# First FFN sparse: rows scattered to their experts during the first attention, normalisings as scale and offset on ScalarE

## The chip, the cores and the metric

The kernel runs on one core of a Trainium2 chip. The metric is the device time of one execution in microseconds (us); three runs of the kernel before gave 2683.31, 2688.42 and 2694.3. Two kernels of this size are told apart from about 0.5% on.

Engines: PE is TensorE (matmul), with PEld its weight loads and PEldq its sequencer's own instructions; DVE is VectorE, ACT ScalarE, POOL GpSimd and SP SyncE, which here issues most DMAs. L12 is line 12 of the kernel.

## The reference

Input x is 16 sequences of 256 tokens with 256 features, so 4096 tokens, or 32 tiles of 128. Four sublayers follow each other, each added to x after a layer norm without weights:

```python
x = x + lightning_attn(layernorm(x))      # 16 heads of 16, decays over the distance, Wqkv, bqkv, Wout, bout
x = x + ffn0(layernorm(x))                # 32 experts, hidden 96
x = x + grouped_attn(layernorm(x))        # rms norm, rotary, 16 query and 4 key heads of 128
x = x + ffn1(layernorm(x))                # 16 experts, hidden 176, 2 per token, and a shared expert of 352

# ffn0: which experts a token has, and with what weight
probs = softmax(x @ gate_weight.T)
top_vals, top_idx = top_k(probs, 8)
cum = cumsum(top_vals / sum(top_vals))
num_keep = min(sum(cum < 0.8) + 1, 8)
rw = top_vals * (arange(8) < num_keep); rw = rw / sum(rw)
out = sum over the 32 experts of  combine[e] * (silu(x @ g_e.T) * (x @ u_e.T)) @ down_e.T
```

Only the up to 8 experts kept have a weight above zero; a dense FFN computes all 32 and multiplies by the weight.

## The kernel before

Every matmul is made of three products: each operand is split into a high part in a rounded format and a low rest, and high x low, low x high and high x high are summed. So each projection appears three times, and each operand costs a rounding copy (usually ScalarE) and a subtraction (usually VectorE).

The program has five stages, one after another with a barrier between them, each written out by hand per engine, with semaphores between the engines.

*lightning_phase* (16 steps of 2 tiles). TensorE runs a step's scores, weighted outputs and projections for the step after; VectorE multiplies scores by decays (`weigh`, la_weighted, L953), normalises the next step's rows (`normalise`, la_hn, L926), adds the result to x (`add_result`, la_xout, L960) and takes statistics two steps ahead. GpSimd takes one power (the inverse deviation) and adds the output bias (la_xb, L699) per step. SyncE loads x two steps ahead and stores results.

*ffn_phase* (8 steps of 4 tiles, 24 chunks of 128 hidden units each). All 32 experts are computed as one FFN with 3072 hidden units: per chunk twelve gate and up matmuls of 512 columns, then twelve of 256 for the down projection. Routing of the next step (statistics, logits, softmax, the eight largest, running shares; L412 to L479) is put between the chunks. Beside it SyncE clears the table rows_by_expert that the second FFN's scatter fills, in eight pieces of 9472 KB (L2451), two of them ahead of the loop.

*grouped_phase* (16 steps of 2 tiles) is the second attention. x is loaded from memory; the second FFN's routing runs inside it, one step late, and GpSimd scatters each row to its two experts' places in rows_by_expert (L1224, 4 indirect transfers a step).

*run_experts* (80 blocks of 128 rows of one expert). Per block SyncE reads the first row from a table and loads 128 rows (L1919), TensorE reads the expert's number (L1993, a `value_load`), does gate and up (L1959), turns the next rows (L1948) and the hidden units (L1968) and projects down (L1979); ScalarE and VectorE copy and gate. Matmul operands of the expert stand at an address computed from its number, so register instructions of TensorE's sequencer stand between the matmuls. *fetch_back* gathers each token's two results with indirect transfers (L2245) and adds the shared expert.

SyncE's queue, GpSimd's queue and TensorE's program are each strictly in the order written. A DMA is issued when SyncE comes to it; SyncE waits there for nothing but the semaphores that are named.

## Time and profile before

| what | us |
|---|---|
| median of three runs | 2688.42 |
| profiled execution, its own time | 2690.73 |
| its span | 2689.1 |
| first lightning result written | 48.5 |
| dense FFN's first load | 292.27 |
| grouped attention's first load | 1197.52 |

TensorE is busy 2396.3 us (89% of the span), VectorE 1857.1 (69%), ScalarE 1236.0 (46%), GpSimd 309.3 (12%); the mean clock granted to TensorE was 0.963.

How to read the rows: a timeline row has its start, its length, engine, line, operation, what it writes and reads, and in brackets how long the engine sat idle before it and what ended that ("issue" means that nothing the profile shows was waited for). Where a row ends in x2, it stands for two instructions, and the length goes from the start of the first to the end of the last. A row of one line has the shortest, median and longest duration in ns, then the start of the first and of the last. A windows row has the window, its length, and busy time with instruction counts of PE, PEld, DVE, ACT and POOL, then clock, DMA share and GB/s.

### The profile page before, as it was taken

To read this page: it belongs to the slowest core of one execution; us is meant where nothing else is said; L and a number is where in the kernel's file an instruction comes from. 1 tells how busy PE (TensorE), PEld (TensorE's weight loads), DVE (VectorE), ACT (ScalarE), POOL (GpSimd) and SP (SyncE) were. 2 spreads that over 40 slices of the span, in tenths; PEclk is the share of its full clock that TensorE was granted. 3 is DMA by queue.
4 is the path that set the end of the run, shared out by engine and by line. 5 is a ranking of instruction groups with operands and counts; after the bars stand their busy time and mean duration, and the time that the engine had idled before them with its cause. 6 is when DMAs were issued, how large, how long until landed. Compare 5 with 4: busy or idle time off the path is not lost. (4 is left out here: it accounts for less than half of the span.)

```text
span 2689.1 us, 51961 instructions
## 1 busy us (share of the span) xinstructions
PE 2396.3 (89%) x16848; PEld 2116.9 (79%) x16848; DVE 1857.1 (69%) x4774; ACT 1236.0 (46%) x3455; POOL 309.3 (12%) x393
## 2 busy tenths in 40 slices
PE   6999499999999999977988988898888889659988
PEld 5777388888888888866887878787888788559977
DVE  5777656656656566547777777777777787586656
ACT  3222333333333333326666666666666666634422
POOL 3111200000000000000011111111101111140054
PEclk9999699999999999998999999999999999879989
DMA  5100613042240440013000000000000000233354
GB/s 196 35 32 24 256 58 147 15 162 78 84 162 2 160 159 5 17 60 138 9 21 22 21 22 21 22 21 22 21 22 21 22 21 17 54 105 116 120 178 145
DMA packets 90027, 188.77 MB, mean 70 GB/s; under 512 B 9403, under 2 KB 31291, under 8 KB 88891
## 3 DMA queue, kind: packets, MB, share of 16 engines
q1 hardware_dynamic: 82323, 164.30, 17.3%
q0 software_dynamic: 7424, 20.98, 2.3%
q8 instruction: 146, 2.39, 0.4%
q14 instruction: 134, 1.10, 0.1%
HBM read 67.81 MB, written 117.44 MB: 69 GB/s over the span
## 5 line engine op out<-in xcount | busy, mean ns | idle before, releaser
L358 ACT CAST f_h_high<-f_gated 128x256 fp32r<-128x256 f32 x384 | 142.9, 408 | 416.8 <-DVE f_gated L530 416.8
L513 DVE TENSOR_TENSOR f_gated<-f_silu,bank 128x512 f32<-128x512 f32 x193 | 132.8, 688 | 288.9 <-PE bank L265 246.6
L1599 ACT ACTIVATE ga_probs<-bank,ga_bias 128x128 f32<-128x128 f32 (+1 forms) x512 | 215.6, 435 | 232.8 <-DVE ga_bias L1738 232.4
L1461 PE MATMUL bank<-ga_kr,ga_q 128*128 128x128 f32 (+1 forms) x1024 | 211.5, 330 | 18.0 <-issue 12.9
L307 PE MATMUL bank<-down_low,f_h_high 128*128 128x256 f32 x768 | 218.7, 285 | 5.2 <-DVE f_h_low L536 5.2
L307 PE MATMUL bank<-f_down_high,f_h_low 128*128 128x256 f32 x768 | 216.1, 281 | 0.0
L307 PE MATMUL bank<-f_down_high,f_h_high 128*128 128x256 f32 x768 | 215.9, 281 | 0.0
L1607 ACT ACTIVATE ga_probs<-ga_probs,ga_rinv 128x128 f32<-128x128 f32 (+1 forms) x512 | 208.6, 469 | 0.0
L1362 DVE TENSOR_TENSOR ga_by_sin<-ga_raw,sin_q 64x512 f32<-64x512 f32 x256 | 175.7, 686 | 8.0
L345 ACT ACTIVATE f_silu<-bank 128x512 f32<-128x512 f32 x193 | 115.2, 597 | 138.3 <-PE bank L265 138.1
L1472 PE MATMUL bank<-ident,ga_probs 128*128 128x128 f32 x768 | 131.1, 280 | 44.9 <-ACT ga_probs L1607 44.7
L536 DVE TENSOR_TENSOR f_h_low<-f_gated,f_h_high 128x256 fp32r<-128x256 f32 x384 | 146.5, 423 | 26.4
L265 PE MATMUL bank<-f_hT_low,f_gate_high 128*128 128x512 f32 x386 | 155.5, 403 | 8.9 <-issue 4.5
L307 PEld LDWEIGHTS bank<-down_low,f_h_high 128*128 128x128 f32 x768 | 145.7, 190 | 15.0 <-DVE f_h_low L536 7.6
L1444 PE MATMUL bank<-ga_hT_low,ga_wq_high 128*128 128x256 f32 x512 | 155.9, 304 | 1.4 <-DVE wq_low L1707 1.4
L1484 PE MATMUL bank<-ga_probsT,ga_v 128*128 128x256 f32 x512 | 156.5, 388 | 0.0
L265 PE MATMUL bank<-f_hT_high,gate_low 128*128 128x512 f32 x386 | 156.4, 405 | 0.0
L265 PE MATMUL bank<-f_hT_high,up_low 128*128 128x512 f32 x386 | 154.0, 399 | 0.0
L953 DVE TENSOR_TENSOR la_weighted<-bank,la_decay 128x384 f32<-128x384 f32 x256 | 126.0, 550 | 40.1 <-PE bank L789 39.6
L530 DVE TENSOR_TENSOR f_gated<-f_gated,f_by_unit 128x256 f32<-128x256 f32 x384 | 146.1, 422 | 10.9 <-issue 4.4
L265 PE MATMUL bank<-f_hT_high,f_gate_high 128*128 128x512 f32 x386 | 153.0, 396 | 0.0
L1461 PEld LDWEIGHTS bank<-ga_kr,ga_q 128*128 128x128 f32 x1024 | 135.6, 193 | 21.8 <-issue 14.3
(338 smaller groups left out, 7336.1 us busy)
## 6 DMA issues: line engine op xcount, KB each, us to landing
rows_by_expert<-zeros SPq DMA_DIRECT2D x8, 9472.0 KB, 28.8
ex_xb<-rows_by_expert SPq DMA_DIRECT2D x80, 128.0 KB, 2.0
results_by_expert<-ex_y SPq DMA_DIRECT2D x80, 128.0 KB, 1.7
gu<-in_gu SPq DMA_DIRECT2D x1, 5632.0 KB, 25.1
f_xin<-x_after SPq DMA_DIRECT2D x9, 512.0 KB, 4.8
la_xin<-in_x SPq DMA_DIRECT2D x16, 256.0 KB, 2.7
x_after<-la_xout SPq DMA_DIRECT2D x16, 256.0 KB, 2.0
x_after<-f_rows SPq DMA_DIRECT2D x8, 512.0 KB, 3.2
```

Of the source, the lines that this page charges most:

```text
L265: last = nc.tensor.matmul(banks_of[r][0:m], wt[a][:, k, j * P:j * P + m], hT[c][:, b, k, :], start=((k, a, c) == products[0]), stop=((k, a ...
L307: last = nc.tensor.matmul(y_banks[k // 2][:, (k % 2) * C:(k % 2 + 1) * C], h[a][0:m, r, k * P:(k + 1) * P], down[c][0:m, j, :], start=(j = ...
L358: nc.scalar.copy(h[0][0:m, r, at], gated[0:m, r, at]).then_inc(high_h_ready, 1)
L513: nc.vector.tensor_tensor(gated[0:m, r], silu[0:m, r], up_banks[r][0:m], ALU.mult).then_inc(gated_ready, 1)
L530: nc.vector.tensor_tensor(gated[0:m, r, at], gated[0:m, r, at], by_unit[0:m, u, at], ALU.mult).then_inc(whole_ready, 1)
L536: nc.vector.tensor_tensor(h[1][0:m, r, at], gated[0:m, r, at], h[0][0:m, r, at], ALU.subtract).then_inc(h_ready, 1)
L1362: return eng.tensor_tensor(by_sin[to, r], raw[frm, r], w[f"sin_{side}"][frm].unsqueeze(1).to_broadcast([half, 2, TOK]), ALU.mult)
L1444: last = nc.tensor.matmul(bank[:, c * TOK:(c + 1) * TOK], wt[a][:, k, ch * HD:(ch + 1) * HD], hT[b][:, k, :], start=((k, a, b) == products ...
L1461: nc.tensor.matmul(s[:, c0:c0 + keys], qh[:, tile * P:(tile + 1) * P], kv[:, 0:keys], start=(tile == 0), stop=False, skip_group_check=True)
L1484: nc.tensor.matmul(out, v[:, 0, cols], probsT[:, hd % 2, 0:TOK], start=True, stop=False)
L1599: last = nc.scalar.activation(probs[:, r, c], s[:, c], ACT.Exp, bias=bias[:, r, tile:tile + 1], accum_out=rsum[:, r, tile:tile + 1])
L1607: last = nc.scalar.activation(probs[:, r, cols], probs[:, r, cols], ACT.Identity, scale=rinv[:, r, tile:tile + 1])
```

## The change

The dense FFN goes. A new class `FirstRouting` holds its routing, `first_experts` its blocks.

1. *In the lightning attention*, a step also routes the rows of the step before it: statistics of the result, normalising on ScalarE as an activation with scale and offset, transposes, twelve logits matmuls, softmax, the eight largest, running shares, ranks by matmul, and the places of the eight slots. GpSimd scatters each tile's rows of 1152 bytes (256 features and the 32 weights) eight times, once per slot, 16 transfers a step, two steps late. A slot that isn't kept goes to a spare row. The attention's own normalising goes from VectorE to ScalarE too, so GpSimd makes an offset beside the inverse deviation, four small instructions instead of two.
2. *The clears* of rows_by_expert move from the dense FFN to the lightning attention: two behind the load of step 2, one in each round of the loop.
3. *first_experts* runs 288 blocks of 128 rows (32 x 8 + 32, a constant), written out, not looped. Before them come the last step's routing, the last 32 scatters, a pad of zeros behind each expert's rows, the table of blocks, and the splitting of weights. GpSimd reads the expert's number too and copies the column of weights that belongs to it.
4. *grouped_phase* no longer loads x alone: GpSimd gathers eight results per token (16 indirect transfers a step, most of them accumulating) and adds two sums. Three steps are fetched ahead.
5. *run_experts* loads its gate and up weights at its start, in four pieces; before they were loaded early in grouped_phase.

TensorE's program in a steady block of the second FFN, before (names: table holds the experts, ex_ are the blocks' tiles; TENSOR_LOAD is the read of the number, ISA and REGISTER_ALU are address arithmetic or waits):

```order
L1979 ISA [waits ex_y_ready,ex_h_ready]
L1979 MATMUL bank<-down_low,ex_h_high 128x256
L1979 REGISTER_ALU
L1979 MATMUL bank<-ex_down_high,ex_h_low 128x256
L1979 MATMUL bank<-ex_down_high,ex_h_high 128x256
L1979 ISA
L1979 MATMUL bank<-down_low,ex_h_high 128x256
L1979 REGISTER_ALU
L1979 MATMUL bank<-ex_down_high,ex_h_low 128x256
L1979 MATMUL bank<-ex_down_high,ex_h_high 128x256
L1993 TENSOR_LOAD table
L1993 ISA x2
```
and in a block of the new first FFN (fe_ are its tiles, rf_hT the turned rows):

```order
L458 MATMUL bank<-ident,fe_xb 128x128 [waits fe_hT_ready,fe_x_loaded_2]
L458 MATMUL bank<-ident,fe_xb 128x128
L477 MATMUL bank<-ident,fe_gated 96x128 [waits fe_h_ready,fe_gated_ready]
L486 ISA [waits fe_y_ready_0,fe_down_split,fe_h_ready]
L486 MATMUL bank<-down_low,fe_h_high 128x256
L486 REGISTER_ALU
L486 MATMUL bank<-fe_down_high,fe_h_low 128x256
L486 MATMUL bank<-fe_down_high,fe_h_high 128x256
L505 TENSOR_LOAD fe_table
L505 ISA x2
L469 ISA [waits fe_gated_ready,fe_gu_split,fe_hT_ready]
L469 MATMUL bank<-gu_low,rf_hT_high 128x192
```
One down projection stands where there were two, each with its pair of address instructions; the read and the waits are the same.

GpSimd's loop of the lightning attention before (la_xb is x with the bias, la_rstd the inverse deviation):

```order
L698 ISA [waits la_result_ready]
L699 TENSOR_TENSOR la_xb<-la_xin,bout 128x512 [waits la_x_loaded_0]
L691 REGISTER_ALU
L693 TENSOR_SCALAR la_veps<-la_mv 128x2 [waits la_var_ready]
L695 TENSOR_TENSOR la_rstd<-la_veps,minus_half 128x2 [waits la_pool_chain]
```
and now (rf_ is the routing's, each `x7` seven more scatters):

```order
L850 TENSOR_TENSOR la_xb<-la_xin,bout 128x512 [waits la_x_loaded_1]
L163 ISA
L164 REGISTER_ALU [waits rf_scattered]
L166 TENSOR_SCALAR rf_veps<-rf_mv 128x2 [waits rf_var_ready]
L167 ISA
L168 TENSOR_TENSOR rf_rstd<-rf_veps,minus_half 128x2 [waits rf_pool_chain]
L169 REGISTER_ALU
L170 TENSOR_TENSOR rf_offset<-rf_mv,rf_rstd 128x2 [waits rf_pool_chain]
L171 REGISTER_ALU
L173 TENSOR_SCALAR rf_offset<-rf_offset 128x2 [waits rf_pool_chain]
L325 DMA first_rows_by_expert<-rf_rows,rf_idx 168064x288 [waits rf_idx_ready]
L325 DMA first_rows_by_expert<-rf_rows,rf_idx 168064x288 x7
```
The routing's inverse deviation and eight scatters came between the bias and the attention's own inverse deviation; eight more stand behind that.

SyncE's queue in the lightning attention, first loads and loop, before:

```order
L2443 DMA down<-in_down 128x6144
L661 DMA la_xin<-in_x 128x512 [waits la_xb_ready,la_hn_ready]
L679 UNCONDITIONAL_BRANCH
L679 ISA
L661 ISA [waits la_xb_ready,la_hn_ready]
L661 DMA la_xin<-in_x 128x512
L671 ISA [waits la_result_ready]
L671 DMA x_after<-la_xout 128x512
L661 ISA [waits la_xb_ready,la_hn_ready]
L661 DMA la_xin<-in_x 128x512
```
and now (x_first is the attention's result, zeros the clear's source):

```order
L2748 DMA down<-in_down 96x8192
L804 DMA la_xin<-in_x 128x512 [waits la_xb_ready,la_hn_ready]
L2740 DMA rows_by_expert<-zeros 128x37x512 x2
L824 UNCONDITIONAL_BRANCH
L824 ISA
L804 ISA [waits la_xb_ready,la_hn_ready]
L804 DMA la_xin<-in_x 128x512
L814 ISA [waits la_result_ready]
L814 DMA x_after<-x_first 128x512
```
Two clears stand between the load of step 2 and all that follows it, the load of step 3 and the first store included.

The core of the diff (the removed routing of the dense FFN, the new tables, the blocks' copies on ScalarE and VectorE and the other loops are left out):

```diff
 ZEROS = 2 * C
+BLOCKS0 = NT * K0 + E0
+REGION0 = NT * P + P
+ROWS0 = E0 * REGION0 + P
...
-                for u in range(2):
-                    t = 2 * i + u
-                    for j in range(NCH):
-                        f, r = t * NCH + j, (u * NCH + j) % 2
-                        m = min(P, hidden - j * P)
-                        if j < NCH - 1:
...
-
-                            for n, (a, c) in enumerate(HALVES):
-                                last = nc.tensor.matmul(y_banks[k // 2][:, (k % 2) * C:(k % 2 + 1) * C],
-                                                        h[a][0:m, r, k * P:(k + 1) * P], down[c][0:m, j, :],
-                                                        start=(j == 0 and k % 2 == 0 and n == 0), stop=(j == NCH - 1),
-                                                        skip_group_check=True)
-                        last.then_inc(h_used, 1)
-
...
+        pool.sem_inc(self.apart, 1)
+        nc.gpsimd.tensor_scalar(self.veps[:], self.mv[:, :, 1], LN_EPS, None, ALU.add).then_inc(self.pool_chain, 1)
+        pool.wait_ge(self.pool_chain, 3 * n + 1)
+        nc.gpsimd.tensor_tensor(self.rstd[:], self.veps[:], self.w["minus_half"][:, 0:self.T], ALU.pow).then_inc(self.pool_chain, 1)
+        pool.wait_ge(self.pool_chain, 3 * n + 2)
+        nc.gpsimd.tensor_tensor(self.offset[:], self.mv[:, :, 0], self.rstd[:], ALU.mult).then_inc(self.pool_chain, 1)
+        pool.wait_ge(self.pool_chain, 3 * n + 3)
+        pool.sem_inc(self.apart, 1)
+        nc.gpsimd.tensor_scalar(self.offset[:], self.offset[:], -1.0, None, ALU.mult).then_inc(self.rstd_ready, 1)
+
+    def normalise(self, act, n, b, x):
+        act.wait_ge(self.rstd_ready, n + 1)
+        for k in range(self.T):
+            self.nc.scalar.activation(self.rows[:, b, k, 0:C], x[:, k], ACT.Identity, bias=self.offset[:, k:k + 1],
+                                      scale=self.rstd[:, k:k + 1]).then_inc(self.rows_ready, 1)
+
...
+    def scatter(self, pool, n, b, k, by_expert):
+        pool.wait_ge(self.idx_ready, n + 1)
+        pool.sem_inc(self.apart, 1)
+        for s in range(K0):
+            self.nc.gpsimd.indirect_dma_start(
+                out=by_expert[:, :], out_offset=bass.IndirectOffsetOnAxis(ap=self.idx[:, b, k, s:s + 1], axis=0),
+                in_=self.rows[:, b, k], in_offset=None).then_inc(self.scattered, 16)
...
+        def load(b):
+            row = sp.value_load(table[0:1, 0, b:b + 1], min_val=0, max_val=E0 * REGION0)
+            if b >= RING:
+                sp.wait_ge(tr_ready, b - RING + 1)
+                sp.wait_ge(weight_ready, b - RING + 1)
+            sp.dma_start(xb[:, b % RING], rows_by_expert[bass.ds(row, P), :]).then_inc(loaded[b % RING], 16)
+
+        def store(b):
+            sp.wait_ge(y_ready[b % 2], b // 2 + 1)
+            sp.dma_start(results_by_expert[(b + 1) * P:(b + 2) * P, :], y[:, b % RING]).then_inc(y_stored[b % RING], 16)
+
...
+        sp.wait_ge(ends_ready, 1)
+        for e in range(E0):
+            row = sp.value_load(end_rows[0:1, e:e + 1], min_val=0, max_val=E0 * REGION0 - P)
+            sp.dma_start(rows_by_expert[bass.ds(row, P), :], zeros[:, 0:WIDTH]).then_inc(padded, 16)
+        sp.wait_ge(table_ready, 1)
+        sp.wait_ge(padded, 16 * E0)
+        sp.wait_ge(routing.scattered, 16 * K0 * NT)
+        for b in range(BLOCKS0):
+            load(b)
+            if b >= LAG:
+                store(b - LAG)
...
+        for b in range(BLOCKS0):
+            e = pool.value_load(table[0:1, 1, b:b + 1], min_val=0, max_val=E0 - 1)
+            pool.wait_ge(loaded[b % RING], 16 * (b // RING + 1))
+            if b >= WEIGHTS:
+                pool.wait_ge(gated_ready, b - WEIGHTS + 1)
+            nc.gpsimd.tensor_copy(weight[:, b % WEIGHTS:b % WEIGHTS + 1], xb[:, b % RING, bass.ds(e + C, 1)]).then_inc(weight_ready, 1)
...
+        for i in range(BLOCKS0 + 2):
+            if i < BLOCKS0:
+                experts[i] = pe.value_load(table[0:1, 1, i:i + 1], min_val=0, max_val=E0 - 1)
+                gate_up(i, experts[i])
+            if i + 2 < BLOCKS0:
+                transpose_x(i + 2)
+            if 1 <= i <= BLOCKS0:
+                transpose_h(i - 1)
+            if i >= 2:
+                project_down(i - 2, experts.pop(i - 2))
...
+        def gate(b):
+            dve.wait_ge(silu_ready, b + 1)
+            dve.wait_ge(weight_ready, b + 1)
+            if b >= 2:
+                dve.wait_ge(h_whole_ready, b - 1)
+            nc.vector.scalar_tensor_tensor(gated[:, b % 2], silu[:, b % 2], weight[:, b % WEIGHTS:b % WEIGHTS + 1],
+                                           gu_banks[b % 2][:, I0:GU0], ALU.mult, ALU.mult).then_inc(gated_ready, 1)
...
             load_behind(0, 2, 0)
+            clear(sp, 0)
+            clear(sp, 1)
             with sp.Fori(0, (STEPS - 4) // 2) as i:
                 for u in range(2):
                     load_behind(2 * i + u + 1, 2 * i + u + 3, 1 - u)
                     store(2 * i + u, u)
+                clear(sp, i + 2)
...
+            def step(t, u, loads, adds=True, look=True):
+                if adds:
+                    pool.wait_ge(result_ready, t + 1)
+                    add_bias(1 - u, loads)
+                if not isinstance(t, int) or t >= 1:
+                    routing.inverse_deviation(pool, t - 1, reused=not isinstance(t, int) or t >= 3)
+                if not isinstance(t, int) or t >= 2:
+                    routing.scatter(pool, t - 2, u, 0, rows_by_expert)
                 if look:
                     inverse_deviation(t + 2)
+                if not isinstance(t, int) or t >= 2:
+                    routing.scatter(pool, t - 2, u, 1, rows_by_expert)
 
             pool.wait_ge(weights_loaded, weights_value)
...
+                        pe.wait_ge(k_ready[0], PAR * (t + 2))
+                    else:
+                        pe.wait_ge(routing.ranks_read, t - 1)
+                    routing.transposes(pe, t - 1, 1 - u, proj_banks[0])
                 outputs(t, u, 3)
+                if not first:
+                    if more:
+                        pe.wait_ge(k_ready[1], PAR * (t + 2))
+                    routing.logits(pe, t - 1, proj_banks[1])
                 if more:
                     project_v(t, 1 - u)
                     scores(t + 1, 1 - u, 0, 0)
                     scores(t + 1, 1 - u, 0, 1)
+                if not first:
+                    routing.ranks(pe, t - 1, proj_banks[0])
 
...
             def step(t, u, loads, first=False, more=True, look=True):
 
                 weigh(t, 0, range(GROUPS), first)
-                if more:
-                    normalise(t + 1, 1 - u)
                 if not first:
                     add_result(t - 1, 1 - u, filled(t, OUT))
+                if not isinstance(t, int) or t >= 2:
+                    routing.place(dve, t - 2, u, proj_banks[0])
+                if not first:
+                    dve.wait_ge(result_ready, t + 1)
+                    routing.statistics(dve, t - 1, xout[:, 1 - u])
                 weigh(t, 1, range(2), first)
                 if more:
                     low_hT(t + 1)
                 weigh(t, 1, range(2, GROUPS), first)
                 weigh(t, 2, range(GROUPS), first)
                 weigh(t, 3, range(GROUPS), first)
+                if not first:
+                    routing.low(dve, t - 1, proj_banks[0])
                 if look:
                     statistics(t + 2, u, loads)
                 dve.wait_ge(high_o_ready, t + 1)
                 low_of(oT[1], o_banks[u], oT[0]).then_inc(o_copied, 1)
+                if not first:
+                    routing.shift(dve, t - 1, proj_banks[1])
                 if more:
                     copy_v(t, 1 - u)
+                if not first:
+                    routing.divide(dve, t - 1)
+                    routing.running_shares(dve)
+                    routing.keep_by_share(dve)
+                    routing.choose(dve, t - 1, 1 - u)
 
             nc.vector.memset(vz[:], 0.0).then_inc(zeros_ready, 1)
...
+            def gather(step, rounds):
+
+                for r in rounds:
+                    for half in range(2):
+                        for k in range(T):
+                            if r > 0:
+                                pool.wait_ge(gathered[half][k], 16 * (K0 // 2 * step + r))
+                            pool.sem_inc(apart, 1)
+                            s = 2 * r + half
+                            op = {} if half == 1 and r == 0 else {"compute_op": ALU.add}
+                            nc.gpsimd.indirect_dma_start(
+                                out=sums[half][:, k], out_offset=None, in_=results_by_expert[:, :],
+                                in_offset=bass.IndirectOffsetOnAxis(ap=places_now[:, k, s:s + 1], axis=0),
...
+            for n, loaded in enumerate(gu_loaded):
+                at = slice(n * E1 // 4, (n + 1) * E1 // 4)
+                sp.dma_start(wn["gu"][:, at], a["gu1"][:, at]).then_inc(loaded, 16)
...
-            def clear(sp, step):
-                sp.dma_start(parts[bass.ds(step * each, each)].rearrange("n p r -> p n r"),
-                             zeros[:].unsqueeze(1).to_broadcast([P, each, ZEROS])).then_inc(zeroed, 16)
```

## Rows read from the trace of the kernel before

**Rows 1.** busy time of each engine by window (columns in the first line)
```profile
core 0: us, PE busy (x) PEld busy (x) DVE busy (x) ACT busy (x) POOL busy (x), PEclk, DMA share, GB/s
100.00:260.00 160.00, 150.46 (x1765) 118.77 (x1761) 117.49 (x265) 40.01 (x80) 20.78 (x29) 1.00 0.09 30
292.00:352.00 60.00, 29.59 (x126) 24.70 (x127) 44.27 (x90) 24.88 (x24) 17.05 (x6) 0.63 0.91 342
400.00:1180.00 780.00, 772.63 (x4460) 676.87 (x4459) 476.14 (x1307) 266.10 (x572) 8.82 (x14) 0.99 0.23 85
...
2480.00:2540.00 60.00, 60.00 (x453) 59.45 (x452) 38.35 (x115) 24.07 (x84) 0.00 (x0) 1.00 0.39 124
```

**Rows 2.** SyncE's queue: first loads of two stages (start, us, line, form)
```profile
292.27 0.82 SPq L71 DMA_DIRECT2D f_xin<-x_after  x2
...
1197.52 0.82 SPq L71 DMA_DIRECT2D ga_xin<-x_after  x2
```

**Rows 3.** VectorE's addition of the attention's result (ns min/median/max)
```profile
L960 DVE TENSOR_TENSOR la_xout<-bank,la_xb x16: 681/684/692, 48.5 to 289.0; 128x512 f32<-128x512 f32 x16
```

**Rows 4.** TensorE's reads of a block's expert, window 2480 to 2500
```profile
L1993 PEldq TENSOR_LOAD <-table x9: 295/298/301, 2481.1 to 2498.1; - x9
```

**Rows 5.** the same line, window 2387 to 2391
```profile
L1993 PEldq TENSOR_LOAD <-table x2: 297/300/303, 2388.7 to 2390.7; - x2
```

**Rows 6.** TensorE's timeline at the block that follows
```profile
2389.52 0.42 PE L1959 MATMUL bank<-gu_low,ex_hT_high 128*128 x1 [0.25 <-issue]
```

**Rows 7.** TensorE's timeline, two down projections of a steady block
```profile
2500.61 0.28 PE L1979 MATMUL bank<-ex_down_high,ex_h_low 88*128 x1
2500.73 0.28 PE L1979 MATMUL bank<-ex_down_high,ex_h_high 88*128 x1
```

**Rows 8.** SyncE's issue of the blocks' loads, window 2364 to 2369
```profile
L1919 SPq DMA_DIRECT2D ex_xb<-rows_by_expert x4: 333/338/343, 2364.9 to 2368.2; - x4
```

**Rows 9.** GpSimd's timeline in a grouped step
```profile
1645.74 0.97 POOL L1224 DMA_INDIRECT rows_by_expert<-ro_rows,ro_idx  x1 [0.30 <-issue]
...
1654.70 0.72 POOL L1089 TENSOR_TENSOR ro_rstd<-ro_veps,minus_half 128x2 f32<-128x2 f32 x1
```

**Rows 10.** VectorE's timeline in a lightning step
```profile
195.16 0.73 DVE L926 TENSOR_SCALAR la_hn<-la_xin,la_mv,la_rstd 128x256 f32<-128x256 f32 x2
...
198.25 0.69 DVE L939 TENSOR_TENSOR la_hT_low<-bank,la_hT_high 128x512 fp32r<-128x512 f32 x1 [0.83 <-ACT la_hT_high L855]
...
206.07 0.74 DVE L915 BATCH_NORM_STATS2 la_stats<-la_xin 128x6 f32<-128x256 f32 x2
```

**Rows 11.** VectorE's routing in the dense FFN (timeline)
```profile
511.29 0.18 DVE L424 TENSOR_REDUCE f_tsum<-f_top 128x4 f32<-128x32 f32 x1
...
513.02 0.17 DVE L435 TENSOR_TENSOR f_cum<-f_cum 128x16 f32<-128x16 f32 x1
...
515.68 0.17 DVE L442 TENSOR_SCALAR f_active<-f_cum 128x28 f32<-128x28 f32 x1
...
516.74 0.18 DVE L452 RECIPROCAL f_rsum<-f_tsum 128x4 f32<-128x4 f32 x1
```

**Rows 12.** GpSimd's addition of the output bias
```profile
L699 POOL TENSOR_TENSOR la_xb<-la_xin,bout x16: 1272/1276/1278, 34.3 to 261.7; 128x512 f32<-128x512 f32 x16
```

**Rows 13.** DMA issues: form, count, KB each, median us to landing
```profile
rows_by_expert<-zeros SPq DMA_DIRECT2D x8, 9472.0 KB, 28.8
...
la_xin<-in_x SPq DMA_DIRECT2D x16, 256.0 KB, 2.7
...
router<-in_router SPq DMA_DIRECT2D x1, 32.0 KB, 18.1
```

**Rows 14.** GpSimd's gathers at the program's end
```profile
L2245 POOL DMA_INDIRECT fb_fetched<-results_by_expert,result_at x64: 945/949/1345, 2564.8 to 2667.0; - x64
...
DMA to landing us min/median/max: 2.7/3.0/6.1
```

**Rows 15.** VectorE's first statistics of the grouped attention
```profile
1205.44 0.75 DVE L1679 BATCH_NORM_STATS2 ga_stats<-ga_xin 128x6 f32<-128x256 f32 x2 [11.21 <-DMA masked<-in_masked]
```

1198 lines of the change are left out of this document (689 added, 509 removed).

## Prediction

> **What bounds the kernel now.** I read the busy times by window first, because the change touches stages with different limits [rows 1]. In the lightning attention TensorE is busy 150.46 of 160 us and VectorE 117.49, so the array sets the pace and VectorE has some 27% of slack. In the dense first FFN the array is busy 772.63 of 780 us at clock 0.99: every matmul taken away there is time. In the second FFN's blocks the array's records cover all 60 us. Then the stage borders: the dense FFN begins at 292.27 and the grouped attention at 1197.52 [rows 2], so the FFN takes 905 us. The lightning attention writes its 16 results from 48.5 to 289.0 [rows 3], 240.5 / 15 = 16.0 us a step. What the page calls the chain that ended last shows only the end of the program, which isn't touched.
>
> **Dense against sparse.** The dense FFN does all 32 experts for every token. The new one does 8 slots of 32, in 288 blocks of 128 rows; their number is a constant of the program (32 x 8 + 32), whatever the router keeps. The question is what one block costs. The nearest thing in the trace is the second FFN's block, built the same way. Its reads of the expert's number start at 2481.1 and, nine of them later, at 2498.1 [rows 4]: 17.0 / 8 = 2.13 us a block. That could be the array or TensorE's sequencer. Two things speak for the sequencer. At the start of the stage, where the array went idle, two reads still stand 2388.7 to 2390.7 = 2.0 us apart [rows 5], and there the array sat idle for 0.25 us before the block's first gate matmul with "issue" as the reason, so nothing but the sequencer held it [rows 6]. The new block has the same read, the same gate addresses and as many waits, but one pair of computed addresses fewer (one down projection for two). If read, four waits and four pairs make up 2.0 to 2.1 us, a pair weighs some 0.24 by my estimate: about 1.83. The array itself needs less: 12 matmuls, none wider than 256 columns, and two of those start 2500.61 and 2500.73, 0.12 us apart [rows 7]: 12 x 0.12 = 1.44 at most. SP issues a load with its read in 1.10 us (three spacings from 2364.9 to 2368.2, [rows 8]); with the store's 0.33 that is 1.45. So the period lies between 1.45 (array and SP) and 2.13 (as now). I take 1.9, nearest to the row in which the array was not the limit, with a little for waits that don't meet. 288 x 1.9 = 547 us.
>
> GpSimd takes part in every block with two things that no row of before shows there: its own read of the expert's number, and a copy of one column at a computed address. From below the two are worth nothing (hidden, if under 1.9 us); from above I use the dearest GpSimd step nearby, one indirect transfer with its gap (1.27, [rows 9]) for each: 2.5 us. I take them as hidden, since the small GpSimd instructions I can see are shorter (a power of two columns takes 0.72, [rows 9]); the upper end is the rival below. [...] No run here shows GpSimd's read.
>
> **The blocks' start.** Before block 0, the last step's routing runs alone: statistics, the power on GpSimd, transposes, logits and the 41 small VectorE instructions counted below, some 17 us by their durations, with the first piece of the weights split in between; I estimate 24 us. Then SP writes one pad per expert, each behind a read: 32 x 1.10 [rows 8] = 35 us, and 2 us to land; only then comes the first load. Beside it GpSimd issues the last 32 scatters (32 x 1.27 = 41 us, done at about 47), and the table is there at about 36. So the pads end last: 24 + 35 + 2 + 2 for the load = about 63. With 4 us of drain the stage is 63 + 547 + 5 = 615 instead of 905: **-290 us**.
>
> **Lightning attention: three loads at once.** VectorE loses the normalising (0.73 us at 195.16) and keeps the rest. It gains per step: statistics of the result (0.74 for two and two short ones, 1.1 together), the low half of the transposed rows (0.69), both as in [rows 10], and 41 small instructions (2 shift, 5 divide, 10 shares, 7 keep, 8 choose, 9 place). The dense FFN runs the same kind: ten of them from 511.29 to 513.19, seven from 515.68 to 516.92 [rows 11], 3.14 / 17 = 0.185 us each, so 7.6. That is 9.4 more and 0.7 less. VectorE's 117.49 us over 160 are 11.7 a step [rows 1], now 20.5. It had 4.3 us of idle a step; some of it remains, as the matmuls in between still wait for it and it for them, and the chain shift, exp on ScalarE, divide adds a hop. I put 6 us on it: 26.5 a step, and TensorE, with 15 to 17 us of work, waits for VectorE at the step's end, for the ranks. GpSimd gains 16 scatters a step: 16 x 1.27 = 20.3, the bias addition stays (1.28, [rows 12]), and two chains of four small instructions (0.72 for the power, about 1.75 each) make 25.1. GpSimd is nearly as late as VectorE, so the step cannot be shorter than 25. I take 26.5 instead of 16.0, bounds 25 and 31. The upper bound is VectorE's 20.5 with 2.5 times the old idle.
>
> One thing more, at the beginning. SP issues two clears of 9472 KB each behind load 2, and load 3 and the store of step 0 behind these. One clear takes 28.8 us to land [rows 13], of which I take 25 as transfer. In the same table the router's 32 KB, issued behind the weights, took 18.1 us, and the 256 KB of x, issued alone, 2.7: a transfer waits for those issued ahead of it on SP's queue. The clears begin when the first step's rows are normalised, some 5 us ahead of result 0 at 48.5 [rows 3], so load 3 lands at about 43.5 + 50 + 2 = 95; VectorE would have been ready for it one step and a bit after result 0, at about 66: a stall of 29 us, once. In the loop one clear falls on two steps (25 of 53 us, with scatters and loads about 40 of 53), which I take as hidden. [...]
>
> Result 1 then comes at about 64.5 + 29 + 13 = 107 (the routing's half step beside it), and result 15 at 107 + 14 x 26.5 = 478 instead of 289: **+190 us**. Some of what the clears cost in the dense FFN is gone from there, but they were hidden behind the array.
>
> **Grouped attention.** x is no longer loaded but gathered: 16 indirect transfers with accumulation a step. At the start nothing covers them: 16 x 1.26 + 3.0 to land ([rows 14] for a gather's 0.95 and its landing, with the 0.30 of [rows 9] between) + 1.3 for the join, and 3 for the first. First statistics come at about 28 us after the stage begins instead of 1205.44 - 1197.52 = 7.9 [rows 2, 15]: **+20 us**. Later 20 of about 67 us on GpSimd's side are free. If accumulating transfers took twice as long (unseen in before), 40 of 67 would still be hidden, and the start would cost 20 more. The gate and up weights of the second FFN now load at its start: between 0 and 25 us (their landing in one piece now), but in four pieces beside a prologue that waits for routing anyway: **+2 us**.
>
> **Sum.** 2690.7 (the profiled execution; its span is 2689.1) + 190 - 290 + 20 + 2 = 2613; that execution lies 2.3 above the median 2688.4, so 2610.
>
> **Rivals.**
> *Blocks at the pace of array and SP.* 1.45 instead of 1.9 x 288 = -130: 2480. For it: the array's records are gapless in [rows 1], so the sequencer may run well ahead of it. Against it: [rows 6].
> *A slower kernel: GpSimd sets the block's period.* Its read and its column copy stand in one line with the load's landing, and VectorE's gating waits for the copied weight, so does SP's next load. At 2.5 us a block: 288 x 0.6 = +173: 2783. It decides from (2688 - 2610) / 288 = 0.27 above 1.9, that is from 2.17 us on; slower by 0.5% from 2.22. For it: no row shows this GpSimd read. Against it: the 0.72 of the power, a longer instruction than a copy of one column.
> *The lightning step is longer: the array falls to its lower clock level.* Idle at every step's end, it may be granted less. [...] Some 5 us a step: 15 x 5 = +72: 2682. [...]
> [...]
>
> **Numbers.** Forecast 0.45, array pace 0.20, early load 0.08, lower clock 0.13, GpSimd pace 0.14. Within 0.5% (2675 to 2702), which is about what a measurement of this kernel tells from no change, lies most of the lower clock's case (0.09); the rest of it is faster. Faster 0.77, same 0.09, slower 0.14. The range takes in the array's pace and goes on to a block of 2.2 us or a step of 32: 2480 to 2710.
>
> **What would show it.** Result 15 at 478 (470 to 490); 26 to 27 us a step, VectorE busy 20 of them, GpSimd 25; a gap of about 29 us before statistics 3; block reads on TensorE 1.9 us apart with "issue" as the reason of the idle array; 63 us from the last result to the first load's landing; statistics of the grouped attention 28 us after its start. Wrong would be: reads 1.45 or over 2.17 apart, or idle time on VectorE in blocks that ends with GpSimd's weight.

## The result: slower, and where the time went

The changed kernel takes 2752.65 us (median of 4 runs, 2749.38 to 2760.38) against 2688.17 us of the kernel before on the same chip: ratio 1.0243 [1.0213, 1.0273]. The forecast was 2610 with a range up to 2710, so both the sign and the range were wrong. The profiled execution took 2752.31 us, its span is 2750.6. Cut at the same places as in the prediction, the spans compare so (before, 2689.1; after, 2750.6):

| stretch | before | after | difference | forecast |
|---|---|---|---|---|
| start to result 15 of the lightning attention | 289.0 | 523.8 | +234.8 | +190 |
| from there to the first command of the grouped attention | 908.5 | 686.9 | -221.6 | -290 |
| from there to its first statistics | 7.9 | 43.1 | +35.2 | +20 |
| from there to the second FFN's start | 1132.3 | 1140.0 | +7.7 | 0 |
| from there to its first block's load | 27.2 | 38.3 | +11.1 | +2 |
| the rest | 324.2 | 318.6 | -5.6 | 0 |
| sum | | | +61.6 | -78 |

Two terms carry the error, 45 us in the lightning attention and 68 us in the sparse FFN; the two later starts add 24.

**The lightning attention.** VectorE's addition of the attention's result, over all 16 steps and then in the window from 50 to 112 us (ns min/median/max, first and last start in us), answers to [rows 3]:

```profile
L1148 DVE TENSOR_TENSOR x_first<-bank,la_xb x16: 678/692/693, 58.4 to 523.8; 128x512 f32<-128x512 f32 x16
L1148 DVE TENSOR_TENSOR x_first<-bank,la_xb x2: 678/686/693, 58.4 to 108.7; 128x512 f32<-128x512 f32 x2
```

Result 1 comes at 108.7 (forecast 107), result 15 at 523.8 (forecast 478). So the stall at the beginning is as forecast, and the 14 steps after it take 415.1 / 14 = 29.65 us instead of 26.5. SyncE's queue shows the stall: the two clears hold the queue for 22.68 us while they are issued, and load 3 behind them for another 23.85 (start, us, line, form); over the stage the issue of such a load takes 0.73 us by the median. So SyncE does wait for more than the named semaphores, other than the section on the kernel before has it. VectorE waits for that load:

```profile
40.76 22.68 SPq L2740 DMA_DIRECT2D rows_by_expert<-zeros  x2
63.88 23.85 SPq L804 DMA_DIRECT2D la_xin<-in_x  x1
```
```profile
98.03 0.75 DVE L1109 BATCH_NORM_STATS2 la_stats<-la_xin 128x6 f32<-128x256 f32 x2 [26.77 <-DMA la_xin<-in_x]
```

What the prediction kept as a rival of 13% is in the busy times by window, which answer to [rows 1] and have its columns:

```profile
200.00:400.00 200.00, 152.90 (x1332) 119.67 (x1332) 129.77 (x452) 45.28 (x94) 124.33 (x159) 0.73 0.69 250
...
328.00:336.00 8.00, 8.00 (x47) 6.21 (x45) 3.01 (x7) 1.81 (x4) 2.44 (x5) 0.50 0.46 157
...
338.00:344.00 6.00, 4.91 (x61) 3.92 (x60) 4.48 (x12) 1.98 (x4) 4.48 (x6) 1.00 0.25 98
344.00:348.00 4.00, 3.11 (x26) 2.47 (x24) 2.18 (x12) 0.27 (x2) 3.22 (x6) 0.55 0.28 111
...
604.00:1200.00 596.00, 482.04 (x3414) 422.27 (x3415) 341.08 (x1029) 261.82 (x997) 57.14 (x286) 0.95 0.44 134
```

Before, the granted clock was 1.00 in the lightning attention; now it is 0.73, and within one step it goes from 0.50 to 1.00 and back. TensorE's timeline shows what that does to matmuls of one line and shape, 128 x 256, and two of the array's waits (start, us, line, tiles, idle time ahead):

```profile
329.54 0.41 PE L904 MATMUL bank<-la_hT_high,wqk_low 128*128 128x256 f32 x1
329.75 0.41 PE L904 MATMUL bank<-la_hT_high,la_wqk_high 128*128 128x256 f32 x1
...
338.95 0.28 PE L904 MATMUL bank<-la_hT_high,wqk_low 128*128 128x256 f32 x1
339.07 0.28 PE L904 MATMUL bank<-la_hT_high,la_wqk_high 128*128 128x256 f32 x1
...
342.07 0.25 PE L204 MATMUL bank<-router_low,rf_hT_high 128*128 128x32 f32 x1 [1.09 <-issue]
351.19 0.23 PE L286 MATMUL bank<-rf_chosen_bf,earlier 128*128 128x64 bf16 x1 [4.07 <-DVE rf_chosen_bf L274]
```

They start 0.21 us apart at the lower level and 0.12 apart at the full one. The level doesn't fall behind the step's longest wait alone: in 344 to 348 us it was 0.55, with the array still busy 3.11 of the 4 us, behind the wait of 1.09 and ahead of that of 4.07 for the ranks' input. In the stretch at 0.50, and up to its end, VectorE waits for the array:

```profile
333.70 1.02 DVE L1141 TENSOR_TENSOR la_weighted<-bank,la_decay 128x384 f32<-128x384 f32 x2 [3.71 <-PE bank L953]
338.12 1.95 DVE L1141 TENSOR_TENSOR la_weighted<-bank,la_decay 128x384 f32<-128x384 f32 x4 [3.40 <-PE bank L953]
```

From 112 to 440 us VectorE's idle time ahead of these products, until the array's bank came, is 55.8 us in 22 waits. The other three rows are the same view of experiments 3 (clock up), 5 (clears gone, clock low) and 4 (both): what nearly doubles these waits is the clock and not the clears.

```profile
  PE bank L953: 55.8, 22
  PE bank L953: 29.8, 23
  PE bank L955: 62.2, 22
  PE bank L955: 31.6, 24
```

And GpSimd has waits of its own. Ahead of the routing's inverse deviation it waits until the scatters of the step before have landed, since these read the rows that are to be written anew (idle time of its engine, times):

```profile
  DMA first_rows_by_expert<-rf_rows,rf_idx: 40.9, 10
```

**The sparse FFN.** TensorE's reads of a block's expert, all 288, and then of two windows (696 to 756, 800 to 1000 us), answer to [rows 4]:

```profile
L505 PEldq TENSOR_LOAD <-fe_table x288: 295/306/579, 604.0 to 1203.4; - x144
L505 PEldq TENSOR_LOAD <-fe_table x22: 297/302/543, 695.6 to 751.5; - x22
L505 PEldq TENSOR_LOAD <-fe_table x103: 295/306/554, 800.0 to 998.9; - x103
```

The mean spacing is 599.4 / 287 = 2.09 us, in the second window 198.9 / 102 = 1.95, in the first 55.9 / 21 = 2.66. The median over all spacings is 1.93, and 95% of them are 1.83 (the estimate for the sequencer) or longer. The first window lies where VectorE works out the results' places, in eight pieces, of which this is one instruction:

```profile
L665 DVE TENSOR_TENSOR fe_scratch<-first_slot,slots x8: 1210/1212/1212, 705.2 to 785.8; 128x1024 f32<-128x1024 f32 x8
```

GpSimd, the slower-side rival, isn't what the blocks wait for: its read takes 288 ns and its copy 185 by the median, and it sits idle until a block's rows land.

```profile
L445 POOLq TENSOR_LOAD <-fe_table x288: 282/288/517, 573.3 to 1198.7; - x144
...
L449 POOL COPY fe_weight<-fe_xb x287: 183/185/1185, 604.1 to 1201.2; 128x1 f32 x144
...
  DMA fe_xb<-first_rows_by_expert: 486.0, 252
```

The address work of TensorE's sequencer has rows of its own in the traces: where the orders of the two blocks have ISA and REGISTER_ALU ahead of the matmuls, these are FUSED_REGOPS and ALU_OP. They are shown for the down projection before, for gate and up now (800 to 1000 us), and behind a read now:

```profile
L1979 PEldq FUSED_REGOPS  x160: 46/46/46, 2388.2 to 2559.9; - x160
L1979 PEldq ALU_OP  x160: 32/32/32, 2388.3 to 2560.0; - x160
...
L469 PEldq FUSED_REGOPS  x206: 46/46/46, 800.8 to 999.9; - x103
L469 PEldq ALU_OP  x205: 32/32/32, 800.9 to 999.8; - x103
...
L505 PEldq FUSED_REGOPS  x288: 151/151/165, 604.6 to 1203.9; - x144
```

Before, that is two pairs for each of the 80 reads (L1993) in the down projection and two in gate and up (160 at L1959); now, for 288 reads, it is two in gate and up (576) and one in the down projection (288 at L486). The transposes, with no computed operand (L1948 and L1968, L458 and L477), have none. The waits that stand alone are EVENT_SEMAPHORE, 51 ns each where the blocks of 800 to 1000 us wait (L456, L466, L476, L484). From the start of one pair to that of the next in the same projection lie 0.24 us by the median, at L1959 and L1979 before and at L469 now, as the prediction estimated for a pair.

Between result 15 and the first block's load lie 77.0 us, with some 2.2 more to its landing; the forecast had 63 to the landing. The wait of VectorE at the stages' border (us in total, times, longest), now and before, and GpSimd's last scatter ahead of it:

```profile
DVE fe_y L675 <- PEq L727: 12.1, 1, 12.1
DVE f_probs L490 <- PEq L584: 2.5, 1, 2.5
526.17 0.96 POOL L325 DMA_INDIRECT first_rows_by_expert<-rf_rows,rf_idx  x1 [0.30 <-issue]
```

The routing from its statistics (536.7) to SyncE's first pad (561.6) takes 25 us and the pads 37 (to 598.3), near the forecast (24 and 35). What is longer is the border of the two stages: VectorE is idle for 12.1 us until line 727, the stage's end, lets go; at the same border before, that wait was 2.5 us. GpSimd has issued its last scatter by 527.1, and VectorE goes on at 536.6. That distance hardly moves: the last routing's statistics begin 10.5 or 10.6 us after that scatter's issue begins in the changed kernel and in every experiment on it except 6, with the clears beside it or without them. In 6, where four additions of 1.28 us stand behind the scatter, it is 15.8. So the border waits for GpSimd's end.

**The two later starts.** The grouped attention's gathers on GpSimd and VectorE's first statistics, which answer to [rows 14, 15]:

```profile
L1649 POOL DMA_INDIRECT ga_even_sum<-first_results_by_expert,ga_places_now x128: 1528/1572/5699, 1214.3 to 2228.3; - x128
L1649 POOL DMA_INDIRECT ga_odd_sum<-first_results_by_expert,ga_places_now x128: 967/1540/2063, 1218.1 to 2232.1; - x128
1253.78 0.75 DVE L1960 BATCH_NORM_STATS2 ga_stats<-ga_xin 128x6 f32<-128x256 f32 x2 [46.37 <-POOL ga_xin L1660]
```

A gather that accumulates is issued in 1.54 to 1.57 us, not 0.95. At the second FFN's start GpSimd has made its last issue by 2417.8 and goes on 14.38 us later; before, the same gap was 4.66 (second row). What it waits for are its last four scatters: their time to landing, now and before, is in the third and fourth rows. Ahead of them SyncE has issued the gate and up weights, which before were loaded in an earlier stage (last row); the first block's load is issued at 2432.0.

```profile
2432.19 8.02 POOL L2213 TENSOR_TENSOR gu_low<-gu,ex_gu_high 128x704 fp32r<-128x704 f32 x4 [14.38 <-issue]
2364.67 7.89 POOL L1932 TENSOR_TENSOR gu_low<-gu,ex_gu_high 128x704 fp32r<-128x704 f32 x4 [4.66 <-DMA rows_by_expert<-ro_rows,ro_idx]
DMA to landing us min/median/max: 6.7/15.5/16.1
DMA to landing us min/median/max: 5.9/6.2/6.7
2393.74 1.84 SPq L2803 DMA_DIRECT2D gu<-in_gu  x4
```

### The profile page after: what moved, and what is told of

It is laid out like the page before. It is cut to its first block and busy times, and to the rows that moved or that the text cites. A ratio compares the mean times of both kernels' runs of the same rounds, so it can differ in the third digit from the quotient of the medians.

```text
span 2750.6 us, 58419 instructions
## 1 busy us (share of the span) xinstructions
PE 2136.8 (78%) x15684; PEld 1881.3 (68%) x15684; DVE 1809.4 (66%) x5087; ACT 1251.0 (45%) x3929; POOL 1065.1 (39%) x1301
## 5 line engine op out<-in xcount | busy, mean ns | idle before, releaser
L325 POOL DMA_INDIRECT first_rows_by_expert<-rf_rows,rf_idx x256 | 264.4, 1033 | 87.8 <-issue 87.8
L469 PE MATMUL bank<-gu_low,rf_hT_high 128*128 x576 | 184.2, 320 | 90.6 <-DVE fe_gated L580 48.9
L580 DVE SCALAR_TENSOR_TENSOR fe_gated<-fe_silu,fe_weight,bank 128x96 f32<-128x96 f32 x288 | 90.2, 313 | 235.2 <-ACT fe_silu L524 234.1
L1649 POOL DMA_INDIRECT ga_even_sum<-first_results_by_expert,ga_places_now x128 | 218.3, 1705 | 63.7 <-issue 43.3
L469 PEld LDWEIGHTS bank<-gu_low,rf_hT_high 128*128 128x128 f32 x576 | 114.8, 199 | 143.5 <-issue 143.3
L1649 POOL DMA_INDIRECT ga_odd_sum<-first_results_by_expert,ga_places_now x128 | 186.6, 1458 | 39.0 <-issue 37.5
L469 PE MATMUL bank<-fe_gu_high,rf_hT_low 128*128 x576 | 165.3, 287 | 0.0
L469 PE MATMUL bank<-fe_gu_high,rf_hT_high 128*128 x576 | 164.0, 285 | 0.0
L1777 PE MATMUL bank<-wo_low,ga_attn_high 128*128 128x256 f32 x512 | 147.3, 288 | 2.7 <-DVE ga_attn_low L1983 1.8
L1725 PE MATMUL bank<-ga_hT_high,wq_low 128*128 128x256 f32 x512 | 146.7, 286 | 0.0
## 6 DMA issues: line engine op xcount, KB each, us to landing
rows_by_expert<-zeros SPq DMA_DIRECT2D x8, 9472.0 KB, 35.2
gu<-in_gu SPq DMA_DIRECT2D x4, 1408.0 KB, 10.6
```

The source lines that it names most:

```text
L325: self.nc.gpsimd.indirect_dma_start(out=by_expert[:, :], out_offset=bass.IndirectOffsetOnAxis(ap=self.idx[:, b, k, s:s + 1], axis=0), in_= ...
L469: last = nc.tensor.matmul(gu_banks[b % 2][:, 0:GU0], hT[a][:, b % 2, k, :], gu[c][:, bass.ds(e, 1), k, :], start=((k, a, c) == products[0] ...
L1649: nc.gpsimd.indirect_dma_start(out=sums[half][:, k], out_offset=None, in_=results_by_expert[:, :], in_offset=bass.IndirectOffsetOnAxis(ap= ...
L1725: last = nc.tensor.matmul(bank[:, c * TOK:(c + 1) * TOK], wt[a][:, k, ch * HD:(ch + 1) * HD], hT[b][:, k, :], start=((k, a, b) == products ...
L1777: last = nc.tensor.matmul(bank[:, j * C:(j + 1) * C], attn[a][:, hd // 2 % HELD, at:at + P], wo[b][:, hd, :], start=((hd, a, b) == sums[0] ...
```

## The experiments

The ratios are to the kernel before, timed beside each run: 2692.47 us for 1, 2, 10 and 11, 2688.16 to 2689.36 for the others; so totals of the two groups that lie within 5 us of each other aren't told apart. Unless said otherwise each is the changed kernel with one edit; "step" is the mean of the 14 steps after result 1, as above (29.65), "block" the mean spacing of TensorE's 288 reads (2.09).

**1. The clears moved.** The clears of the second FFN's table go from the lightning steps into the sparse blocks, on SyncE's queue.

```diff
-            clear(sp, 0)
-            clear(sp, 1)
-                clear(sp, i + 2)
+            if b % 2 == 0:
+                clear(sp, b // 2)      # 148 pieces of 512 KB, beside the blocks
```


> The eight clears are taken out of the lightning attention and issued in 148 pieces of 512 KB beside the 288 blocks. Theory B (the clears' traffic delays the scatters' landing, for which GpSimd waits 4.7 to 6.0 us a step, and the loads): the stall at the start goes (29 us) and the step falls from 29.6 to about 27.5, result 15 at about 465 instead of 523.8, total about 2695. Theory A (the array's low clock sets the step): only the stall goes, result 15 at 495, total 2723. Blocks stay at 1.93 if the DMA engines have room, else they lose what the start won.


Measured: 2824.59 us, 1.0504 [1.0482, 1.0527]. Result 1 comes at 83.0 instead of 108.7, so the stall was the clears'. GpSimd no longer waits for scatters, only for the statistics:

```profile
  DVE rf_mv L157: 39.6, 15
```
Yet the step is (498.8 - 83.0) / 14 = 29.7, no shorter, at clock 0.74. The clears alone aren't what made the steps long. The blocks went to 2.37 us, +80 over the 288: the move loses more than it gains.

**2. The array kept busy, once a step.** 36 transposes of a constant into a bank that is free then, ahead of the ranks.

```diff
+                    for _ in range(36):
+                        nc.tensor.transpose(proj_banks[0][:, 0:P], w["ident"][:], w["ident"][:])
                     routing.ranks(pe, t - 1, proj_banks[0])
```


> TensorE does 36 transposes of a constant into a free bank while it would wait for the ranks at the end of each lightning step; nothing else changes. Theory A: the granted clock of the lightning attention rises from 0.73-0.77 to over 0.95, some 40 matmuls of 256 columns a step take 0.12 instead of 0.21 us, 3 us a step, result 15 at about 480, total 2752 - 42 = 2710. Theory B or C (DMA traffic, or VectorE's and GpSimd's own work, set the step): clock up, step unchanged at 29.6, total 2752 or a little more.


Measured: 2752.81 us, 1.0232 [1.0214, 1.025]; step (512.4 - 108.3) / 14 = 28.9, clock 0.79 between 200 and 440 us. The clock still fell behind the step's second idle time (placing and statistics on VectorE; in one step the array waits 1.45 us there, until 317.15, and 318 to 327 us are at 0.50). Too weak a test of the clock, so:

**3. The array kept busy, twice a step.** As 2, and 18 transposes more, behind the transposes of the normalised rows, once the bank that they write is free.

```diff
+                    pe.wait_ge(k_ready[1], PAR * (t + 1))
+                    if not isinstance(t, int) or t >= 2:
+                        pe.wait_ge(routing.shifted_ready, t - 1)
+                    for _ in range(18):
+                        nc.tensor.transpose(proj_banks[1][:, 0:P], w["ident"][:], w["ident"][:])
```


> As the filler run, with 18 more transposes of a constant where TensorE waits 2 us for VectorE's place and statistics, behind the turning of the next rows. Theory A (the array's low level sets the step, and after the first filler it still fell behind that second gap): clock over 0.95 through the step, VectorE's two waits of 3.7 and 3.4 us become 1.5 to 2, step 26 us instead of 28.9 to 30.4, result 15 at about 475, total 2752 - 48 = 2704. Theory C (VectorE's and GpSimd's own work sets the step): clock up, step 29 to 30 as it was, total 2750.


Measured: 2737.22 us, 1.0182 [1.0165, 1.0199]. The clock is up (0.94, below), the step is (513.3 - 109.0) / 14 = 28.9. With nearly the full clock it is 0.75 us shorter, not the 3 us that would bring it to the forecast's 26.5, and GpSimd still waits for scatters, 42.8 us in 12 waits:

```profile
200.00:440.00 240.00, 209.40 (x2094) 177.32 (x2096) 160.88 (x583) 54.34 (x113) 159.42 (x202) 0.94 0.71 258
```

**4. Both at once.** The fillers of 3, and the clears beside the blocks (on GpSimd's queue, since SyncE's is the blocks').

```diff
+            if b % 2 == 0:
+                clear(pool, b // 2)
```


> Both fillers of the run before, and the clears out of the lightning attention: GpSimd's queue issues them in 148 pieces of 512 KB beside the blocks. With the clock up, what was left of the step's irregularity (34.6, 36.0 and 32.2 us in single steps) is put down to the clears. Theory A and B together: steps of 26 to 27 us, no stall at the start (result 1 at 83), result 15 at 83 + 14 x 26.3 = 451; GpSimd waits for VectorE's statistics and not for its scatters. Theory C alone: steps 29, result 15 at 487. Blocks as in the run that tells the clears on GpSimd's queue by themselves.


Measured: 2759.15 us, 1.0271 [1.0249, 1.0293]. The lightning attention is now what the prediction worked out: the additions of the result (all, and 50 to 100 us), the window from 200 to 440 us, and GpSimd's waits.

```profile
L1157 DVE TENSOR_TENSOR x_first<-bank,la_xb x16: 677/678/692, 59.4 to 455.8; 128x512 f32<-128x512 f32 x16
L1157 DVE TENSOR_TENSOR x_first<-bank,la_xb x2: 678/678/678, 59.4 to 84.7; 128x512 f32<-128x512 f32 x2
```
```profile
200.00:440.00 240.00, 219.87 (x2265) 185.65 (x2265) 178.25 (x636) 57.25 (x119) 172.43 (x219) 0.96 0.28 105
```
```profile
  DVE rf_mv L157: 20.0, 6
  DMA first_rows_by_expert<-rf_rows,rf_idx: 6.9, 9
```
Result 1 was at 84.7, so the step is (455.8 - 84.7) / 14 = 26.5. Each cause alone gave at most 0.8 us a step (2 and 3; the clears, moved by themselves in 1 and 5, nothing), both together 3.1: where one is taken away the other is late in its place. The gain of 68 us up to result 15 went into the blocks (2.34).

**5. The clears' queue.** The clears on GpSimd's queue as in 4, no fillers.


> Only the clears: out of the lightning attention, in 148 pieces beside the blocks, issued by GpSimd's queue instead of SyncE's. In SyncE's queue they made a block 2.37 us instead of 2.09. If that was the queue (block loads behind a piece), blocks come back to 2.0 to 2.1 and the total is 2752 - 25 = 2727; if it was the engines' bandwidth or the memory, blocks stay at 2.3 to 2.4, total about 2810.


Measured: 2814.8 us, 1.047 [1.0452, 1.0488]; step (506.7 - 82.7) / 14 = 30.3, block 2.375. As slow as on SyncE's queue (2.37): it isn't the queue that costs the blocks but the traffic, with the DMA engines' share at 0.68 instead of 0.44 from 700 to 1100 us. The granted clock there was 0.86 instead of 0.95; whether it fell because the blocks came later or is a cause of it, no run separates. A part of it can be seen at the sequencer, whose reads of the expert get longer (median 306 ns in the changed kernel):

```profile
L510 PEldq TENSOR_LOAD <-fe_table x288: 295/410/1160, 585.9 to 1267.3; - x144
```

**6. More work on GpSimd.** Four more additions of 128 x 512 a step.

```diff
+                    for k in range(4):
...
+                        nc.gpsimd.tensor_tensor(extra[:], w["bout"][:].unsqueeze(1).to_broadcast([P, T, C]),
+                                                w["bv"][:].unsqueeze(1).to_broadcast([P, T, C]), ALU.add).then_inc(extra_done, 1)
```


> GpSimd does four more additions of 128x512 (1.28 us each, some 5.4 us with their waits) behind the second half of the scatters of every lightning step from step 2 on; nothing else changes. If GpSimd's queue sets the step, it grows by about 5 us, result 15 at about 590, total 2820. If VectorE and TensorE set it and GpSimd has 2 to 4 us to spare, it grows by 1 to 3 us, total 2770 to 2790.


Measured: 2809.14 us, 1.0444 [1.0426, 1.0461]; step (577.7 - 109.5) / 14 = 33.4, +3.8 for some 5.1 of added work (1.28 each, [rows 12]). GpSimd had little more than 1 us to spare at most, since a part of the 3.8 can be the clock's, which fell from 0.73 to 0.68 (200 to 440 us).

**7. Less work on VectorE.** Running shares and threshold left out of the steps, so all 8 experts of a token are kept there.

```diff
                     routing.divide(dve, t - 1)
-                    routing.running_shares(dve)
-                    routing.keep_by_share(dve)
+                    routing.skip_shares(dve)
```


> The running shares and the threshold are left out of the routing of steps 0 to 14 (all eight largest are kept): 17 small VectorE instructions become 3, about 2.7 us less at the end of a lightning step, where TensorE waits for the ranks. Theory C (VectorE's work sets the step): step 27 us, result 15 at 486, total 2715. Theory A: the same or more, since the array's idle gap shrinks by as much. GpSimd: nothing, total 2752.


Measured: 2733.92 us, 1.0165 [1.0148, 1.0182]; step (499.5 - 107.0) / 14 = 28.0, -1.6 for 2.7 us taken from VectorE. The clock rose to 0.82 with it (200 to 440 us), so not all of it is VectorE's own time.

**8. The same on the unhindered step.** 7 and 4 together, with 12 fillers for 36.


> Fillers (12 and 18), clears out of the lightning attention, and the running shares and threshold left out (17 small VectorE instructions become 3, 2.7 us). What sets the 26.5 us that are left at full clock: if VectorE's work, the step falls to 24; if GpSimd's 25.1 us with its waits, it stays at 26 to 26.5.


Measured: 2751.7 us, 1.0232 [1.0214, 1.025]; step (441.5 - 82.9) / 14 = 25.6, -0.9 for the same 2.7, at clock 0.90 against 0.96 in 4 (200 to 440 us). So 26.5 isn't VectorE's chain alone; GpSimd's 25.1 of forecast work is next.

**9. Normalising on ScalarE alone.** The kernel before, with only the lightning attention's normalising moved.

```diff
-                    nc.vector.tensor_scalar(hn[:, k], xin[:, b, k], mv[:, k, 0:1], rstd[:, k:k + 1],
-                                            ALU.subtract, ALU.mult).then_inc(hn_ready, 1)
+                    nc.scalar.activation(hn[:, k], xin[:, b, k], ACT.Identity, bias=offset[:, k:k + 1],
+                                         scale=rstd[:, k:k + 1]).then_inc(hn_ready, 1)
```


> The kernel before with one part of the change alone: the lightning attention's normalising as scale and offset on ScalarE (and GpSimd's two more small instructions). Since TensorE is busy 150 of 160 us there, VectorE's 0.7 us a step were not on the path: 2690, within 0.3% of before. If VectorE's order was on the path, up to 16 x 0.7 = 11 us faster; if ScalarE's wait for GpSimd's offset comes into the path, up to 10 us slower.


Measured: 2687.45 us, 0.9994 [0.9984, 1.0003], result 15 at 288.2 (289.0 before). That part of the change costs and gives nothing.

**10. The results' places early.** All eight pieces ahead of block 0 rather than between the blocks.


> The eight pieces of find_results go from between the blocks (every fourth from block 48 on) to before the first block, where VectorE waits for the pads. If they are what stretches those blocks (spacings of 5.1 us), the reads there fall to 1.93 and the blocks' stage is 30 us shorter, total about 2722. If the stretch has another cause, nothing changes or the start becomes later by up to 29 us, total 2752 to 2781.


Measured: 2743.73 us, 1.0196 [1.0174, 1.0218]. Blocks 48 to 95 went from 2.58 to 1.95 (-30 us), blocks 0 to 47 from 2.03 to 2.35 (+15), as the pieces now hold VectorE until 620, while the first load comes at 600 as before; in all -9 (-13 by the ratios). The pieces' 30 us are shown.

**11. Gathers that don't accumulate.** Each gather writes over the sum. Of the two sums each keeps its last result alone, so six of a token's eight results are lost, and x with them.

```diff
-op = {} if half == 1 and r == 0 else {"compute_op": ALU.add}
+op = {}
```


> The gathers of the grouped attention write instead of accumulating, so seven of eight results of a token are left out of its sum. If the accumulation is what makes a gather last 1.57 us instead of 0.95, the first statistics of the grouped attention come at about 29 us after its start instead of 43.1, and the step falls from 68.4 to 67.7: 25 us in all. If the many gathers themselves (packets, waits per round) cost it, both stay.


Measured: 2778.23 us, 1.0321 [1.0289, 1.0353]. The issue falls back to 0.95 to 0.98 us, so the accumulation is what makes it long (1.54 to 1.57 with it):

```profile
L1649 POOL DMA_INDIRECT ga_even_sum<-first_results_by_expert,ga_places_now x128: 942/984/5151, 1226.3 to 2255.4; - x128
L1649 POOL DMA_INDIRECT ga_odd_sum<-first_results_by_expert,ga_places_now x128: 940/946/1447, 1228.8 to 2257.9; - x128
```
But the start to the first statistics only goes from 43.1 to 39.3, since each round still waits for the one before to land (six idle times of 0.78 to 3.59 us in the first 16 gathers, 11.1 in all), and the grouped step goes up, from 68.5 to 70.1. Why shorter gathers made longer steps I can't say; it stays open.

**12. The clears in small pieces.** The clears stay in the lightning attention, but 24 of the 296 tables behind each step's store, instead of two big ones ahead and one every two steps.

```diff
-                clear(sp, i + 2)
+                    clear(sp, (2 * i + u) * 24, 24)
```


> The changed kernel with the evenly spread clears alone. The start's stall of 25 us goes; the array's level stays at 0.73 to 0.77, so the step stays at 29.6: result 15 at 499, total 2752 - 25 = 2727. If the clears' order cost each step too, result 15 falls below 490.


Measured: 2732.99 us, 1.0168 [1.0147, 1.0189]. Result 1 at 85.2, the stall is gone; step 30.5. -20 in all.

**13. With the fillers.** As 12, with the fillers of 3 and half of the results' pieces early, the others 16 blocks apart.


> All that the runs so far point to, the clears left in the lightning attention but in 12 pieces of 24 tables behind each store and one of 8, so that none stands ahead of load 3; both fillers; find_results half before the first block, half every sixteenth block. If the two clears at the start and the uneven steps were the clears' order in SyncE's queue, not their traffic: no stall (result 1 at 85), steps 27 us, result 15 at 463, blocks 2.05, total about 2675, faster than the kernel before by 0.5%. If it is their traffic (the scatters land late): steps 28 to 29, result 15 at 480, total 2695, no difference from before.


Measured: 2715.54 us, 1.0098 [1.008, 1.0116], the best version that I ran, and still slower than the kernel before, by 1%. Step (501.6 - 85.5) / 14 = 29.7, block 2.02; so neither of the two outcomes expected came. The clock, 0.94 with the same fillers in 3, was 0.86 (200 to 440 us). GpSimd's waits say what is left, more of them than in any other:

```profile
  DMA first_rows_by_expert<-rf_rows,rf_idx: 48.9, 11
```

**14. The same early pieces with the clears in the blocks** (4 and the pieces of 13).


> The run with both fillers and the clears on GpSimd's queue, and of the eight pieces of find_results four before the first block and four every sixteenth block. The early ones cost nothing if VectorE is done with them when the first rows land: 4 x 3.2 = 13 us off, and the later ones no longer hit each other, 10 us more. Total 20 us below the run without it, below the kernel before if the clears on GpSimd's queue cost the blocks nothing.


Measured: 2744.73 us, 1.0209 [1.0192, 1.0226]; lightning step 26.7, block 2.32. The pieces give 14 us, the clears stay dear here.

## Why the prediction was wrong, step by step

**The step that failed first: "26.5 a step", with the clears "which I take as hidden" and the clock as a rival beside it.** For a step in which neither comes in, the sum held: experiment 4 measured 26.5, with VectorE busy 19.7 us of it (178.25 / 240 x 26.5; forecast 20.5). That it came out to the tenth is luck, as the 6 us of idle time in it were a guess. In the changed kernel both come in. The array, which waits at several places of a step, is granted half its clock for a part of it (0.50 from 328 to 336 us), and then VectorE waits for the array (55.8 us from 112 to 440, 31.6 in experiment 4). And GpSimd waits until the scatters have landed, 40.9 us with the clears beside them, 6.9 in experiment 4 and none in 1, where they are gone. I had priced the two one at a time, and each looked harmless or was given away as a rival. They cost 3.1 us a step together, 44 us over the 14 steps, and little shows as a gain until both are gone. The rival's price (+5 a step) was more than the two causes together cost, its chance of 13% far too low. No run shows 5 us a step for the clock: the fillers took 0.8 off with the clears in place (experiment 3) and 3.8 where these were gone (30.3 in 5, 26.5 in 4). What pointed to it: [rows 1] had the clock at 0.63 where the array was busy 29.59 of 60 us, and in the changed kernel it was 0.73 with 152.90 of 200. (That rival's sum has a slip: 15 x 5 is 75, not 72.)

**The second: "288 x 1.9 = 547 us".** The quiet block came out as worked (1.83 at the short end, median 1.93), but I multiplied the median of a quiet block. The eight pieces that work out the results' places, each with three instructions like the one above and one of 0.19 us (3.85 together), lie from block 48 to block 79 and were in the change; I gave them neither a price nor a cover. They cost 30 us (experiment 10), which is 8 x 3.85 = 31: VectorE's whole time for them, with nothing beside it. The other 16 us of the mean over the median are spread over the stage and stay open. What holds a quiet block, in the window from 800 to 1000 us, are two rows (busy time, mean ns, then idle time ahead and what ended it):

```profile
L469 PEld LDWEIGHTS bank<-gu_low,rf_hT_high 128*128 128x128 f32 x205 | 38.7, 189 | 55.3 <-issue 55.3
L469 PE MATMUL bank<-gu_low,rf_hT_high 128*128 x205 | 64.2, 313 | 34.8 <-DVE fe_gated L580 22.8 <-DVE rf_hT_low L572 12.0
```
A block's first gate weights come after 0.54 us (55.3 / 103) in which TensorE waited for nothing that the profile shows. The array's own idle time ahead of the matmul, 0.34 us a block, is put down to VectorE's results, but these are as a rule there: in three blocks of four the sequencer's wait for the gating passes within 0.06 us of the instruction ahead of it. This agrees with "the sequencer" as what holds the block, but not with the sequencer alone: from a read to the first gate weights lie 0.87 us (median), and from these to the next read 1.01 more, in which the matmuls are issued. The rival at the pace of array and SyncE (1.45) is refuted. So is the slower one: GpSimd was idle 486 of the 600 us, with 288 ns for the read that no row of before had shown.

**The border between the stages, which the sum doesn't have: 13.** The 63 us from the last result to the first load's landing begin with the last routing's work, as if it could start at once. It began 12.9 us after result 15 (523.8 to 536.7), and VectorE's wait at the border was 12.1 of them, 2.5 before. GpSimd now has scatters up to the stage's last moment, and the border waits for its end, 10.5 us after the last scatter's issue begins, clears or not. What GpSimd does between 527.1 and its next instruction at 538.0 no run shows. (The drain at the stage's other end, forecast with 4, was of that size: last read at 1203.4, one block, and the grouped attention's first command at 1210.7.)

**"+20" for the grouped start: 35.** The bound was named ("if accumulating transfers took twice as long (unseen in before)", 20 more at the start) and the lower one taken. The first 16 gathers took 35 us (1214.3 to 1249.4) and not 20: the longer issue of the 14 that accumulate makes some 8 of that, waits for the round before to land some 7. The two stand in for each other: without the accumulation (experiment 11) the start was only 3.8 us shorter. Later the gathers aren't fully covered either (+7.7 over the stage); no run separates that.

**"+2" for the weights: 11.** I asked when the weights would land, not what lands behind them. The gate and up weights, 4 pieces of 1408 KB, are issued from 2393.7 on and land after 6.2 to 15.8 us; the shared expert's weights, issued behind them from 2396.1 on, land after 34.7 to 36.8. So the last scatters, issued from 2411.8 on, go beside these: the DMA engines' share is 0.71 from 2412 to 2432 us, and 0.57 from 2354 to 2364.6 before. They landed after 15.5 us instead of 6.2, and GpSimd, which waits for them, goes on 10 us later than before; the blocks' loads wait for them. That this traffic is the cause is read from the order of the rows, not tested.

**What held.** The stall at the start (result 1 at 108.7 for 107): load 3 did not pass the clears, and the early load (0.08) did not come: the load's issue itself was held on SyncE for 23.85 us behind the clears' 22.68. Leaving the dense FFN is the gain that it was said to be, though of 222 us and not 290, and the normalising on ScalarE was nothing (experiment 9).

## What to carry to other kernels

When an array at full load becomes one that waits several times a step (here its clock went from 1.00 to 0.73), price its clock in the sum and not as a rival, and price it together with the transfers that the new waits depend on: here each hid the other, at most 0.8 us a step alone and 3.1 together. A cover that is used (the array's bound stage over the clears) has to be found anew when that stage goes: here the clears cost 25 us of stall and part of each step in one place, 70 to 80 us in the other. And a stage's period is its median times the count only after every piece of work that is run between the periods has been given a price.

## What the runs showed of the hardware

- A register read on TensorE's sequencer, 306 ns by the median, rose to a median of 410 ns and a maximum of 1160 ns beside clears of 512 KB (experiment 5; 336 ns in 1), while the blocks' loads landed only 0.2 to 0.3 us later (2.2 us, then 2.4 and 2.5). A block became 0.28 to 0.29 us longer, and the rest of that wasn't found.
- An indirect gather that accumulates takes 1.54 to 1.57 us of GpSimd's queue, one that writes 0.95 to 0.98.
- 36 small transposes in one of a step's two idle times raised the clock from 0.73 to 0.79 only; 18 more in the second one raised it to 0.94. With the same fillers it was 0.86 where GpSimd's waits for scatters were longest (experiment 13).
- A stage's border came 10.5 us after GpSimd had begun to issue its last scatter, in thirteen traces with and without large writes beside it; 15.8 in the one where 5.1 us of other work stood behind that scatter.
